# Splitting adjacency blocks whole instead of in halves, in a graph layer with nearest neighbours

## The diff under test

Three functions use the constants: the high parts on ScalarE, the low parts on VectorE, and the products on TensorE. With the new values each of them handles a block of 128 x 2048 at once. TensorE then does the eight products with the high part first, and after them the four with the low part. The space of the high parts is the same, 32 KB per partition.

```diff
--- before.py
+++ after.py
@@ -24,9 +24,9 @@
 PART_TILES = TILES // PARTS
 RING = 4
 BLOCK = QT * SLAB
-HALVES = 2
+HALVES = 1
 HALF = BLOCK // HALVES
-HIGHS = 4
+HIGHS = 2
 TOPK = 4
 ROWS = 4
 ROW = P // ROWS
```

## The program it belongs to

```
N, D = 8192, 128                       # adj is N x N, float32
h   = relu(layernorm(x))
lap(A, v) = d * (A @ (d * v)),  d = 1 / sqrt(rowsum(A))
z   = leaky_relu(lap(adj, h) @ W1 + b1, 0.1)
S   = exp(-sqrt(max(|zi|^2 + |zj|^2 - 2 zi.zj, 0) + 1e-10) / 2)
S   = S, the 4 largest of each row kept, the rest 0
out = x + lap(S + adj, h) @ W2 + b2
```

## Where the time went without the edit

| | before |
|---|---|
| median of 3 runs | 2975.66 us |
| profiled execution | 2974.33 us, span 2972.5 us |
| mean granted TensorE clock, share of 2.4 GHz | 0.954 |
| TensorE matmuls busy | 2574.1 us, 87% |
| VectorE busy | 2531.8 us, 85% |
| ScalarE busy | 1445.3 us, 49% |
| HBM traffic | 342 GB/s over the span |
| chain of waits, largest shares | TensorE 54%, transfers 18%, VectorE 17% |
| VectorE steps for one slab of z in pass 2 (L901, L904, L908, L910) | 0.69, 0.69, 0.49, 0.69 us |
| VectorE neighbour sum in pass 3, per tile (L1014, L1017) | 0.69 and 1.08 us |

### Its profile

One profiled execution on the slowest core, in us unless ns is written; L12 is line 12 of the kernel. 1 busy time (PEld: TensorE's weight loads), 2 busy tenths in 40 slices (PEclk: granted clock), 3 DMA queues, 4 the chain that ended last, 5 costly groups with the idle time before them and its releaser, 6 DMA issues.

```text
span 2972.5 us, 35614 instructions
## 1 busy us (share of the span) xinstructions
PE 2574.1 (87%) x10434; PEld 1753.9 (59%) x10434; DVE 2531.8 (85%) x2173; ACT 1445.3 (49%) x1306; POOL 784.7 (26%) x1016
## 2 busy tenths in 40 slices
PE   2245667899999999899999999999689999999998
PEld 1232223334577777666666666666467676776776
DVE  7988888777798999878888888888788999998998
ACT  1220000000267777555656565555566666665665
POOL 0000000000000000033434334343265545544363
PEclk8577889999999999999999999999899999999999
DMA  9999999898898998678888888888899999999997
GB/s 356 357 355 367 374 364 370 352 345 328 302 353 342 342 350 324 240 312 339 335 336 339 332 341 334 336 339 332 294 339 375 347 376 350 373 359 351 362 366 284
DMA packets 185817, 1016.09 MB, mean 342 GB/s; under 512 B 23698, under 2 KB 56723, under 8 KB 69011
## 3 DMA queue, kind: packets, MB, share of 16 engines
q1 hardware_dynamic: 159554, 974.32, 84.2%
q0 software_dynamic: 16384, 33.59, 4.2%
q10 hardware_dynamic: 9808, 7.34, 0.8%
HBM read 734.14 MB, written 281.02 MB: 342 GB/s over the span
## 4 chain that ended last, share of the span: by engine, by line
PE 54%; DMA 18%; DVE 17%; issue 6%; ACT 3%; POOL 1%; DVEq 1%; SPq 1%; ACTq 0%; POOLq 0%
DMA ring<-at_blocks 16%; PE psum L1187 10%; DVE ring_lo L877 8%; PE psum L1188 8%; PE psum L1190 8%; PE psum L1100 7%; PE psum L1140 7%; PE psum L1134 5%; PE psum L1135 5%; DVE acc L846 3%; PE psum L1195 3%; ACT a_hi L675 2%; DMA xu<-x 1%; DVE gat L1014 1%; PE psum L1093 1%
## 5 line engine op out<-in xcount | busy, mean ns | idle before, releaser
L877 DVE TENSOR_TENSOR ring_lo<-ring,a_hi 128x1024 fp32r<-128x1024 f32 x800 | 948.0, 1234 | 96.3 <-ACT a_hi L675 91.0
L675 ACT ACTIVATE a_hi<-ring 128x1024 fp32r<-128x1024 f32 x800 | 805.3, 1053 | 355.7 <-DMA ring<-at_blocks 245.8
L970 DVE TENSOR_REDUCE seg_max<-row 128x16 f32<-128x2048 f32 x256 | 578.7, 2281 | 122.3 <-ACT row L744 120.0
L744 ACT ACTIVATE row<-psum,nsq_col 128x2048 f32<-128x2048 f32 x256 | 505.1, 1973 | 341.1 <-PE psum L1195 341.1
L846 DVE TENSOR_TENSOR acc<-acc,ring 128x2048 f32<-128x2048 f32 x224 | 514.0, 2294 | 95.5 <-DMA ring<-at_blocks 90.2
L1100 PE MATMUL psum<-ring,hw 128*128 128x512 f32 x896 | 439.8, 647 | 127.5 <-DMA ring<-at_blocks 127.1
L1187 PE MATMUL psum<-z_hi 128*128 128x512 f32 x1024 | 434.4, 424 | 3.1 <-ACT row L744 3.1
L1134 PE MATMUL psum<-a_hi,w_hi 128*128 128x512 f32 x1024 | 407.1, 398 | 33.6 <-DVE w_lo L1003 20.4
L1188 PE MATMUL psum<-z_lo,z_hi 128*128 128x512 f32 x1024 | 407.2, 398 | 0.0
L1100 PEld LDWEIGHTS psum<-ring,hw 128*128 128x128 f32 x896 | 180.1, 207 | 376.9 <-issue 281.9
L1135 PE MATMUL psum<-a_hi,w_lo 128*128 128x512 f32 x1024 | 402.5, 393 | 0.0
(11 more groups left out here) (132 smaller groups left out, 2096.0 us busy)
## 6 DMA issues: line engine op xcount, KB each, us to landing
ring<-at_blocks SPq DMA_DIRECT2D x656, 1024.0 KB, 6.4
scores<-row SPq DMA_DIRECT2D x256, 1024.0 KB
hw_table<-hw_out ACTq DMA_DIRECT2D x4, 1024.0 KB, 9.6
near_row<-scores,near_i POOLq DMA_INDIRECT x256, 3.3
w_table<-w_all SPq DMA_DIRECT2D x4, 1024.0 KB, 10.2
gat<-w_table,gather_i POOLq DMA_INDIRECT x256
xs<-x SPq DMA_DIRECT2D x16, 256.0 KB, 6.6
out<-outs SPq DMA_DIRECT2D x16, 256.0 KB, 5.7
```

Of the source, the lines that this page charges most:

```text
L675: nc.scalar.activation(a_hi[:, (HALVES * this[2] + hf) % HIGHS, :], ring[:, this[2], hf * HALF:(hf + 1) * HALF], ACT.Copy).then_inc(hi_mad ...
L744: nc.scalar.activation(rows[row][:, i * CHUNK * SLAB:(i + 1) * CHUNK * SLAB], bank(i % 2 * CHUNK, CHUNK), ACT.Identity, bias=nsq_col[:, ds ...
L877: nc.vector.tensor_tensor(ring_lo[:, this[2], here], ring[:, this[2], here], a_hi[:, (HALVES * this[2] + hf) % HIGHS, :].bitcast(f32), ALU ...
L970: nc.vector.tensor_reduce(seg_max[:, row, segs], rows[row][:, i * CHUNK * SLAB:(i + 1) * CHUNK * SLAB].rearrange("p (s e) -> p s e", e=SEG ...
```

## Measured

New time over old: 1.0215, so slower.

The kernel with whole blocks took 3040.61 us (median of 4 runs, 3026.69 to 3049.06), the kernel before 2972.92 us in the runs beside it. The ratio is 1.0215, with a 95% interval of 1.0162 to 1.0267: the change costs about 68 us. The profiled execution took 3046.40 us with a span of 3044.6 us, against 2974.33 and 2972.5 us.

What follows compares the result with a forecast made beforehand. TensorE was taken to bound pass 2, with transfers, VectorE and TensorE close together in pass 3. The sum was 2975.7 + 32 (pass 2) + 16 (pass 3) - 13 (saving) = about 3010 us, range 2970 to 3060 us.

Steps and rivals of the forecast that it cites:

- the longer hold of a slot: Passes 2 and 3: a ring slot is held 1.2 us longer after landing, beside a landing time near 5.9 us.
- the loop through the buffers of high parts: Passes 2 and 3: the high part of block k waits for block k-2; slack shrinks from 2.6 us to nearly nothing.
- the first products of a block start later: Passes 2 and 3: a block's first product starts about 0.9 us later, its first low product about 2 us later.
- The term for pass 3: Pass 3: 1 us lost in each of 16 slabs, adding 16 us.
- The term for pass 2: Pass 2: 2 us lost in each of 16 slabs, adding 32 us.
- The saving: Pass 3 and after pass-2 slabs, where VectorE paces: some 0.1 us saved per block, 10 to 15 us in all.
- The strongest argument for the other side: Passes 2 and 3: transfers pace pass 3, ring blocks hide pass 2's latency, saved VectorE time stays: 2962 us; faster, chance 0.12.

## Looking back

### Why the prediction was right or wrong

**The direction and the mechanism were right, the size was half.** The forecast was that blocks split whole would be slower, 3010 us in a range of 2970 to 3060 us, because two whole buffers leave no slack between the release of a buffer and the first low product that needs it. Measured were 3040.6 us against 2972.9 us, a ratio of 1.0215 (1.0162 to 1.0267): 68 us lost where 34 us were forecast. The main cause is ScalarE's copy of a whole block into one of two whole buffers: with that alone, and VectorE and TensorE still in halves, the kernel took 3049.0 us, a ratio of 1.025 (1.0207 to 1.0293), no less than the whole loss. With copies in halves and the buffers released just as late it took 2978.6 us, a ratio of 1.002 (0.9993 to 1.0047). With whole blocks ScalarE waits for TensorE (333 us in the trace, where 246 us of waits for transfers were its largest before), has no lead when VectorE or ScalarE turn to something else, and the wait is passed on to VectorE (190 us in place of 91 us) and TensorE.

**The step that failed is the longer hold of a slot, which the sum put at nothing.** The longer copy costs in two ways. The first, which was priced, is the loop through the buffers of high parts. With four whole buffers in place of two the kernel took 3011.1 us, a ratio of 1.0124 (1.0061 to 1.0187), and with the copy to four whole buffers made in two instructions 3009.4 us, a ratio of 1.0115 (1.0082 to 1.0148). So about 30 of the 68 us are this loop. The second is that a slot of the ring, into which blocks are loaded, is held longer. The forecast named it, with 1.2 us, but had no term for it, and 39 us are left with four whole buffers. The chains of waits show one block of pass 3 from the start of its high part to the end of its last low product: 4.5 us in the kernel before (2538.17 to 2542.66 us of its span) and 5.5 us after the change (2542.66 to 2548.16 us of its own span), so 1.0 us longer. That a longer hold costs by itself was shown with halves kept and only the reload of a slot put off by at least half a block's products (6 x 0.23 = 1.4 us): 3063.5 us, a ratio of 1.0303 (1.0282 to 1.0325), with the wait of ScalarE for transfers up from 246 to 408 us.

**How far the slots account for the 39 us is argued and not shown.** By the traces, putting the reload off cost 15 us in pass 2 and 68 us in pass 3. With four whole buffers 25 and 20 us were left, and 20 and 30 us with the copy in two instructions. In pass 3 the slots can carry all of that. In pass 2 the reload, put off by more than the 1.0 us, cost less than what is left, so 5 to 10 us there may have another cause; pass 1, whose work no edit touches, scatters by 8 us between the traces. What was not tried apart is the lateness of the low products themselves, since they are what frees a slot. That the first products of a block start later is no part of it: with them early again the time stayed at 3009.4 us.

**The term for pass 3 was right for the loop and short by the slots.** The forecast took 1 us lost per slab (one of the 16 strips of the output) there, 16 us. The trace shows 39.8 us more in pass 3, 2.5 us per slab, of which four whole buffers gave back 19 us. Transfers were busy 0.94 of the time in that pass before and 0.90 after: they nearly pace it, and a slot that comes free late is hardly made up for. With the reload alone put off, 68 of the 79 us by which the trace was longer were in pass 3.

**The term for pass 2 was near, in part by luck.** 2 us per slab, 32 us, were forecast for the loop and 40.3 us measured, but four whole buffers gave back only 16 us of them. The stops forecast are there: stops of TensorE over 1.5 us ahead of a low product are 5 in this pass before the change, 12 after it and 5 with four whole buffers. TensorE's time without a product rose from 19 to 36 us. The other 23 us are in its busy time for the same 1920 products, and here a cost comes in that was not foreseen, its clock. A stop of 1.82 us at a slab's end was followed by 7 us at 1.2 GHz, and the granted clock of the pass fell from 0.99 to 0.95. An estimate from these shares: two levels of 0.5 and 1 make it 2 x 0.05 x 510 = 51 us at the low level after and 2 x 0.01 x 470 = 9 us before, and at half speed the difference costs about 21 us. It is not the root of the loss: with ScalarE's copy alone whole the clock of pass 2 was 0.98, and the pass was still 30 us longer.

**The saving hardly came.** The forecast counted 10 to 15 us back where VectorE paces. VectorE did save 22 us of work over the kernel, but most of it where it doesn't pace. In the neighbour sums of pass 3, where it does, low parts start 4.04 us apart after (2518.20, 2522.21, 2526.29, 2530.32 us) and 4.09 us before (2512.28, 2516.34, 2520.46, 2524.56 us): 0.05 us a block, for some 60 blocks 3 us. Of the output steps and of the stretches after each slab of pass 2 no gain is to be seen beside the losses.

**The strongest argument for the other side** was that blocks already in the ring hide the latency in pass 2, and transfers pace pass 3 whatever the split, with 2962 us. Each of the two passes lost 40 us. Transfers do nearly pace pass 3, but they don't pace it whatever the split: their own start hangs on the end of a block's products.

### What to carry to other kernels

When a chain of engines hands work on in pieces through fixed room, count for each buffer the time from its release to its next use at the engine that sets the pace, and compare it with the work that this engine still has. Halving the number of pieces in the same room takes away lead from both sides: the pieces take longer to make, and there are fewer of them. Here it saved 61 us of work on two engines that had time to spare, and cost 68 us. The slack is worth estimating before the change: by the durations of the instructions it was 2.6 us in the kernel before (2971 us), 1.2 us with the later release of half buffers (2979 us), 0.35 us with ScalarE's copy alone whole (3049 us) and 0.1 to 0.2 us with all of it whole (3041 us).

Then do the same sum for every other buffer that the same piece holds. A stage's gain or loss in latency is paid at each ring that waits for its end, and where transfers are almost always busy, as in pass 3 here, a late release is hardly made good.

### What the runs showed of the hardware

A fall of TensorE's clock can follow a short stop, but needn't. In pass 2 after the change 1.82 us without a product, at 978.9 to 980.7 us, were followed by 1.2 GHz until about 989 us, and in that time products started 0.43 us apart in place of 0.23 us. Of the twelve stops of 1.7 to 1.9 us ahead of low products, from 935 to 1273 us, five were followed by 1.2 GHz (clock in the 4 us from 1 us after the stop 0.50 to 0.53) and seven by 2.4 GHz (1.00). In the kernel before the clock of the 40 us stretches from 810 to 1250 us was 1.00 throughout, though it had five such stops of 1.5 to 1.9 us; after, five of those eleven stretches were at 0.91. So a stop of that length is a risk and no certain cost, and what decides is not shown here.

Two `tensor_tensor` on VectorE that follow each other without a wait overlap a little: two of 1024 took 2.35 us, two of 2048 4.49 us, so the gain of the larger one is only 0.1 us per block where VectorE is the limit (2.35 against 2.25 us).
